# Perceiver block with a mixture-of-experts feed-forward: gates moved to each expert's output sum, router beside the up layers, halves of values by ScalarE and VectorE, another order of layers

### What is the reference?

```python
x = x + _L0_xattn_ref(_layernorm(x), ctx_1024, ctx_1024, ...)
x = x + _L0_attn_ref(_layernorm(x), ...)
x = x + _L0_ffn_ref(_layernorm(x), ...)

def _L0_ffn_ref(x, ...):                    # F = 2048, E = 8, K = 2
    nx = _ln(x, ln_g, ln_b)
    probs = softmax(nx @ router_w)
    w = probs * top2_mask; w = w / sum(w)
    h1 = _gelu(einsum('th,ehf->etf', nx, up_W) + up_b)
    i0, i1, i2 = [0, 4], [1, 5], [2, 6]
    s0 = _gelu(_ln(h1[i0] @ spec0_W + spec0_b, ln0_g, ln0_b))
    t1 = _gelu(h1[i1] @ spec1a_W + spec1a_b)
    s1 = _ln(t1 @ spec1b_W + spec1b_b, ln1_g, ln1_b)
    s2 = _gelu(h1[i2] @ spec2_W + spec2_b)
    h2 = h1.at[i0].set(s0).at[i1].set(s1).at[i2].set(s2)
    out_e = einsum('etf,efh->eth', h2, down_W) + down_b
    return einsum('eth,te->th', out_e, w) + x
```

### What was edited?

The order of layers becomes up0, up1, spec0, spec1a, spec1b, down0, up2, spec2, down2, up3, down1, down3. Each expert's down products are summed alone in PSUM, and VectorE adds them, times the expert's gate per row, to `x`. The gates are therefore not needed before the first down layer: the router's products, softmax and choice run beside up1, spec0 and spec1a, and no gate is spread over partitions. The two row norms ahead of the experts are worked out from one set of statistics. ScalarE reads an output tile twice and writes both the staging tile and the high part (VectorE makes one high part in four of an up layer, one in two of the applied norms), VectorE makes every low part, and Pool has no part in the loop. The steps of the norms sit after single chunks, scaling is apart from the variance, and the squares are summed with adds in place of strided reductions. The program of the halves is written out twice, with no loop over halves. The output leaves in two parts.

```diff
-    ("up0", "gelu", 4, "xn", "h1", 0, False),
-    ("spec0", "norm", 16, "h1", "pre", 0, True),
-    ("up1", "gelu", 4, "xn", "h1", 1, False),
-    ("spec1a", "gelu", 16, "h1", "h2", 1, False),
-    ("spec1b", "norm", 8, "h2", "pre", 1, True),
-    ("down0", "down", 16, "h1", "y", 0, False),
-    ("up2", "gelu", 4, "xn", "h2", 2, False),
-    ("spec2", "gelu", 16, "h2", "h1", 2, True),
-    ("down2", "down", 16, "h1", "y", 2, False),
...
+    ("up0", "gelu", 4, "xn", "h1", 0),
+    ("up1", "gelu", 4, "xn", "h2", 1),
+    ("spec0", "norm", 16, "h1", "pre", 0),
+    ("spec1a", "gelu", 16, "h2", "h1", 1),
+    ("spec1b", "norm", 8, "h1", "pre", 1),
+    ("down0", "down", 16, "h2", "y", 0),
+    ("up2", "gelu", 4, "xn", "h1", 2),
+    ("spec2", "gelu", 16, "h1", "h2", 2),
+    ("down2", "down", 16, "h2", "y", 2),
+    ("up3", "gelu", 4, "xn", "h2", 3),
+    ("down1", "down", 16, "h1", "y", 1),
+    ("down3", "down", 16, "h2", "y", 3),
...
+APPLY_IN = {"spec1b": "spec0", "down2": "spec1b"}
...
-    ("up1", "second"): ("mean", "spec0"), ("up1", "end"): ("squares", "spec0"),
-    ("spec1a", "four"): ("variance", "spec0"), ("spec1b", "spread"): ("apply", "spec0"),
-    ("down0", "second"): ("mean", "spec1b"), ("down0", "end"): ("squares", "spec1b"),
-    ("up2", "end"): ("variance", "spec1b"), ("spec2", "end"): ("apply", "spec1b"),
+    ("spec1a", 0): ("mean", "spec0"), ("spec1a", 1): ("squares", "spec0"),
+    ("spec1a", 3): ("variance", "spec0"), ("spec1a", 4): ("scale", "spec0"),
+    ("down0", 0): ("mean", "spec1b"), ("down0", 1): ("squares", "spec1b"),
+    ("down0", 3): ("variance", "spec1b"), ("spec2", "start"): ("scale", "spec1b"),
...
+        def vector_high(name, n):
+
+
+            return n % 2 == 1 if name in NORMS else name.startswith("up") and n % 4 == 3
...
-                    s.activation(stage[slot][:], f_ps[:, slot, 0:TOK], ACT.Gelu,
-                                 bias=bias).then_inc(f_read, 1)
+                    ins = s.activation(stage[slot][:], f_ps[:, slot, 0:TOK], ACT.Gelu, bias=bias)
+                    if not vector_high(name, n):
+                        ins = s.activation(one(hid[dst][0], q * (4 * per) + n),
+                                           f_ps[:, slot, 0:TOK], ACT.Gelu, bias=bias)
+                    ins.then_inc(f_read, 1)
...
-                if last:
-                    factor = one(gate, half * (E // 2) + e)
-                    v.tensor_tensor(high, tile, factor, ALU.mult)
-                    v.tensor_tensor(tile, tile, factor, ALU.mult).then_inc(h_hi_made, 1)
-                else:
-                    v.tensor_copy(high, tile).then_inc(h_hi_made, 1)
...
+            def low_tile(half, q, per_q, name, dst, n):
+
+                dve.wait_ge(f_read, at(half, TILES_HALF, q, per_q, FILL_BASE[name] + n + 1 + 4))
+                hi, lo = (one(t, q * per_q + n) for t in hid[dst])
+                if vector_high(name, n):
+                    link(v.tensor_copy(hi, stage[n % 4][:]))
+                v.tensor_tensor(lo, stage[n % 4][:], hi.bitcast(f32), ALU.subtract).then_inc(h_made, 1)
...
-                        v.tensor_reduce(sums[:, 1 + k], sq[k % 2][:].rearrange("p f t -> p t f"), AX,
-                                        ALU.add).then_inc(sq_summed, 1)
+                        if k == 0:
+                            v.tensor_copy(sq_total[:], sq[0][:]).then_inc(sq_added, 1)
+                        else:
+                            dve.wait_ge(sq_added, half * 8 + (4 * k0 + k))
+                            v.tensor_tensor(sq_total[:], sq_total[:], sq[k % 2][:], ALU.add)\
+                                .then_inc(sq_added, 1)
...
+            def add_expert(half, name, e, i):
...
+                v.scalar_tensor_tensor(x[:, i], y_ps[:, i], rt[:, 5, i, (E // 2) * half + e:(E // 2) * half + e + 1],
+                                       x[:, i], ALU.mult, ALU.add).then_inc(y_read, 1)
...
-            with pe.Fori(0, HALVES) as half:
-                for name, kind, kt, src, dst, e, last in LAYERS:
+            for half in range(HALVES):
+                for name, kind, kt, src, dst, e in LAYERS:
```

More of the change, by code:

```diff
@@ L44 @@
              "spec2": 16, "down0": 0, "down1": 0, "down2": 0, "down3": 0}
+DOWNS = [name for name, kind, *_ in LAYERS if kind == "down"]
 NORMS = ["spec0", "spec1b"]
-NORM_OUT = {"spec0": "h1", "spec1b": "h2"}
+NORM_OUT = {"spec0": "h2", "spec1b": "h1"}
+APPLY_IN = {"spec1b": "spec0", "down2": "spec1b"}
+LAST_READER = {"up0": ("down1", 1), "up1": ("down3", 1), "spec1a": ("spec0", 0), "norm spec0": ("spec1a", 0),
+               "up2": ("spec1b", 0), "spec2": ("down0", 0), "norm spec1b": ("spec2", 0), "up3": ("down2", 0)}
 STEPS = {
[4 rows of a table removed]
[4 rows of a table added]
 }
-NORM_AFTER = {layer: norm for (layer, _), (step, norm) in STEPS.items() if step == "apply"}
 def layer_chunks(name, kt):
@@ L310, in spread_tiles @@
         def spread_tiles(name, q, i):
-            if (name, "spread") not in STEPS:
+            if name not in APPLY_IN:
                 return ()
@@ L316, in spread_tiles, with hook, y_count @@
             return range(per * (4 * q + i), per * (4 * q + i + 1))
+        def hook(name, q, i):
+            return STEPS.get((name, 4 * q + i), (None, None)) if isinstance(q, int) else (None, None)
+        def vector_high(name, n):
+            return n % 2 == 1 if name in NORMS else name.startswith("up") and n % 4 == 3
+        def y_count(half, name):
+            return 2 + 2 * (half * len(DOWNS) + DOWNS.index(name))
         block = life.enter_context(nc.Block())
@@ L455, in _ @@
                 .then_inc(once("router_consts"), 1)
[L456 to L470, removed]
-                for name, kind, kt, src, dst, e, last in LAYERS:
[L472 to L481, removed]
+            deviations(2 * TT, "x2")
         @block.scalar
@@ L563, in _, with wait_free, apply @@
-            with act.Fori(0, HALVES) as half:
-                for name, kind, kt, src, dst, e, last in LAYERS:
-                    per = OUT_TILES[name] // layer_chunks(name, kt)
+            def wait_free(half, writer):
+                reader, back = LAST_READER[writer]
+                if half >= back:
+                    act.wait_ge(w_used, (half - back) * CHUNKS_HALF + CHUNK_BASE[reader] + CHUNKS[reader] + 4)
+            def apply(half, norm, n):
+                k0 = NORMS.index(norm)
+                act.wait_ge(scaled, half * 8 + 4 * k0 + n // 4 + 1)
+                act.wait_ge(h_made, half * TILES_HALF + STAGE_BASE[norm] + n + 1)
+                if n == 0:
+                    wait_free(half, "norm " + norm)
+                targets = [stage[n % 4][:], hid[NORM_OUT[norm]][0][:, n]]
+                for dst in targets[:1] if vector_high(norm, n) else targets:
+                    ins = s.activation(dst, pre[:, n], ACT.Gelu if k0 == 0 else ACT.Identity,
+                                       bias=column(f"ln{k0}_b", half, 0, 0, n),
+                                       scale=column(f"ln{k0}_g", half, 0, 0, n))
+                ins.then_inc(applied, 1)
@@ new lines, in squares @@
+            def squares(half, norm):
+                k0 = NORMS.index(norm)
+                for k in range(4):
+                    act.wait_ge(centred, half * 8 + (4 * k0 + k + 1))
+                    if k >= 2:
+                        act.wait_ge(sq_added, half * 8 + (4 * k0 + k - 1))
+                    s.activation(sq[k % 2][:], pre[:, 4 * k:4 * k + 4], ACT.Square).then_inc(sq_made, 1)
+            for half in range(HALVES):
+                for name, kind, kt, src, dst, e in LAYERS:
+                    per = OUT_TILES[name] // CHUNKS[name]
+                    if half == 0 and name == "spec0":
+                        act.wait_ge(once("logits_less_max"), 1)
+                        s.activation(rt[:, 1], rt[:, 0], ACT.Exp).then_inc(once("router_exp"), 1)
+                    if kind == "gelu":
+                        wait_free(half, name)
@@ L569, in _ @@
                             for n in spread_tiles(name, q, i):
-                                apply(half, 0, STEPS[name, "spread"][1], n)
+                                apply(half, APPLY_IN[name], n)
                             for j in range(per):
@@ L592, in _ @@
                                                  ACT.Identity, bias=bias).then_inc(f_read, 1)
[L593 to L606, removed]
+                            if not (half == HALVES - 1 and name == LAYERS[-1][0]):
+                                high(half, q, CHUNK_BASE[name] + 4, i)
+                            step, norm = hook(name, q, i)
+                            if step == "squares":
+                                squares(half, norm)
         @block.vector
@@ L883, in free @@
-            def free(half, dst, name):
-                order = [l[0] for l in LAYERS]
-                k = order.index(name)
-                readers = [l[0] for l in LAYERS if l[3] == dst]
-                before = [n for n in readers if order.index(n) <= k]
```

(123 more changed lines are left out.)

211 lines of the change are left out of this document (90 added, 121 removed).

### What did one profiled run look like?

How to read it: one execution, slowest core, us unless ns; L and a number is a source line. 1 busy time by engine, 2 the same in 40 slices (tenths; PEclk the granted TensorE clock), 3 DMA queues, 4 the chain that set the end, 5 groups by cost and what they waited for, 6 DMA issues and landing times.

```text
span 3093.6 us, 71184 instructions
## 1 busy us (share of the span) xinstructions
PE 2977.9 (96%) x28530; PEld 2344.2 (76%) x28530; DVE 1504.8 (49%) x2020; ACT 1418.1 (46%) x1277; POOL 1131.1 (37%) x856
## 2 busy tenths in 40 slices
PE   6999999999999999999999999976999999999998
PEld 4777777777777777777777777745998988999987
DVE  5333333333333333333333333346587766568877
ACT  1444444444444444444444444421445444455444
POOL 3444444444444444444444444311032423022332
PEclk8999999999999999999999999987999999999999
DMA  4100000110100000000000001001545445545443
GB/s 198 28 27 24 27 27 24 27 27 24 27 27 24 27 27 25 25 27 27 24 27 27 24 27 27 10 28 57 197 157 190 171 164 194 179 167 189 162 164 142
DMA packets 53229, 231.78 MB, mean 75 GB/s; under 512 B 6040, under 2 KB 6296, under 8 KB 31776
## 3 DMA queue, kind: packets, MB, share of 16 engines
q1 hardware_dynamic: 53152, 230.73, 22.2%
HBM read 230.19 MB, written 0.52 MB: 75 GB/s over the span
## 4 chain that ended last, share of the span: by engine, by line
PE 89%; DVE 5%; issue 2%; ACT 1%; DMA 1%; POOL 1%; ACTq 0%; DVEq 0%; SPq 0%; POOLq 0%
PE kv_ps L1024 37%; PE f_ps L1269 19%; PE o_ps L1070 12%; PE s_ps L1058 12%; PE y_ps L1256 4%; PE kv_ps L1045 3%; DVE stage L879 1%; PE pm L1138 1%; ACT w_hi L531 1%; DMA w_raw<-w_dram 1%; DVE h_hi L878 1%; DVE w_lo L624 0%; DVE sums L916 0%; POOL h_lo L466 0%; PE pm L1186 0%
## 5 line engine op out<-in xcount | busy, mean ns | idle before, releaser
L492 ACT ACTIVATE probs<-s_ps 128x2048 f32<-128x2048 f32 x392 | 737.7, 1882 | 720.8 <-PE s_ps L1058 720.8
L403 POOL TENSOR_TENSOR ctx_lo<-ctx_raw,ctx_hi 128x512 fp32r<-128x512 f32 x196 | 252.0, 1286 | 1118.5 <-DVE ctx_hi L665 1118.5
L413 POOL TENSOR_TENSOR k_var<-k_var,neg_half 128x16 f32<-128x16 f32 x196 | 571.2, 2914 | 15.5 <-POOL k_var L409 0.2
L466 POOL TENSOR_TENSOR h_lo<-stage,h_hi 128x256 f32 x240 | 256.8, 1084 | 698.6 <-DVE h_hi L881 396.5
L690 DVE TENSOR_TENSOR k_n<-k_centred,k_var 128x496 f32<-128x496 f32 x196 | 134.4, 686 | 711.6 <-POOL k_var L413 711.6
L624 DVE TENSOR_TENSOR w_lo<-w_raw,w_hi 128x2048 fp32r<-128x2048 f32 x164 | 381.8, 2331 | 170.3 <-ACT w_hi L531 169.6
L1269 PE MATMUL f_ps<-h_hi,w_hi 128*128 128x256 f32 x1536 | 429.1, 279 | 13.1 <-POOL h_lo L466 13.1
L1269 PE MATMUL f_ps<-h_lo,w_hi 128*128 128x256 f32 x1536 | 427.8, 278 | 0.0
L1269 PE MATMUL f_ps<-h_hi,w_lo 128*128 128x256 f32 x1536 | 427.7, 278 | 0.0
L1070 PE MATMUL o_ps<-probs,v_sb 128*32 128x256 f32 x6272 | 381.4, 384 | 0.1
L531 ACT ACTIVATE w_hi<-w_raw 128x2048 fp32r<-128x2048 f32 x164 | 313.1, 1912 | 134.3 <-DMA w_raw<-w_dram 91.1
(11 more groups left out here) (191 smaller groups left out, 5012.4 us busy)
## 6 DMA issues: line engine op xcount, KB each, us to landing
w_raw<-w_dram SPq DMA_DIRECT2D x160, 1024.0 KB, 4.8
ctx_raw<-ctx_dram SPq DMA_DIRECT2D x196, 256.0 KB, 2.6
qkv_w<-qkv_w_dram SPq DMA_DIRECT2D x1, 3072.0 KB, 12.9
bias_rows<-bias_rows_dram SPq DMA_DIRECT2D x1, 1280.0 KB, 16.5
wq<-wq_dram SPq DMA_DIRECT2D x1, 1024.0 KB, 5.4
wk_rows<-wk_dram SPq DMA_DIRECT2D x1, 1024.0 KB, 7.5
wv<-wv_dram SPq DMA_DIRECT2D x1, 1024.0 KB, 9.6
out_w<-out_w_dram SPq DMA_DIRECT2D x1, 1024.0 KB, 17.7
```

What stands on the lines that cost most here:

```text
L403: g.tensor_tensor(ctx_lo[r % 2][:], raw[r % 4][:], ctx_hi[r % 2][:].bitcast(f32), ALU.subtract).then_inc(ctx_lo_made, 1)
L413: g.tensor_tensor(k_var[:, 2], k_var[:, 1], neg_half[:].to_broadcast([P, H]), ALU.pow)\
L466: g.tensor_tensor(lo, stage[i][:], hi.bitcast(f32), ALU.subtract)\
L492: s.activation(probs[half][:], s_ps[:], ACT.Sigmoid).then_inc(probs_made, 1)
```

### How long did it take before?

| | |
|---|---|
| median of 3 runs | 3088.66 us (3084.19 to 3095.18) |
| the profiled execution | 3095.31 us, span 3093.6 us |
| PE busy | 2977.9 us (96%) |
| DVE busy | 1504.8 us (49%) |
| ACT busy | 1418.1 us (46%) |
| POOL busy | 1131.1 us (37%) |
| chain that ended last | PE 89%, DVE 5%, issue 2%, ACT 1%, DMA 1%, POOL 1% |
| `w_raw` loads | x160, 1024.0 KB, 4.8 us to landing |

### What happened to the run time?

New time over old: 0.9765, so faster.

The changed kernel takes 3021.61 us (median of 4, 3017.08 to 3023.51), the kernel before 3091.92 us (median of 4). The ratio on record is 0.9765, 95% interval 0.9742 to 0.9787 (the two medians alone give 0.9773): 2.3% faster, some 70 us. The forecast was 3031 us.

The account below looks back on a forecast made before the run. TensorE was taken to set the feed-forward's pace, its products unchanged in number. 3088.7 - 18.5 (ahead) - 37 (between products) - 2 (behind) gave about 3031 us, 8 times in 10 between 3010 and 3056.

Parts of the forecast that it names:

- The front: Ahead of the feed-forward's first product: router, gate spread, bias product and second statistics go, so it starts 18.5 us earlier.
- The loop: Between first and last feed-forward product: fewer direct dependences, no Pool step or gate multiplications; 37 us of about 71 back.
- undisturbed 873: TensorE time in us for the feed-forward's 6144 and 768 products without waits, as 697 + 176.
- The tail: Behind the last feed-forward product: the change gives about 2 us.

### Why the forecast held, and where it missed

The forecast was 3031 us, from 18.5 us at the front, 37 in the loop and 2 at the end. The kernel took 3021.6. Direction and mechanism held, and all three terms were too small, by 1.0, 4.5 and 4.5 us; 4.2 us more came from ahead of the changed code. The 37 us were given, not added up from parts, so that they came this close is partly luck.

**The main cause.** Of the 71.8 us between the two profiled executions 41.5 lie in the loop over the experts' layers, 19.5 ahead of it and 6.5 behind it. The loop over the experts' layers went from 944.1 to 902.6 us because TensorE hardly waits there any more: pauses between its products fell from 49.0 to 16.0 us, and time lost at the low clock behind them from 15.5 to 1.9. The largest part of that comes from the new way to split a tile, which takes work off VectorE. With the old way to split a tile put back (two products on VectorE in place of the gates, all high parts there, low parts by Pool) the loop took 930.8 us; with all high parts on VectorE and low parts by Pool but no products, 916.1; with the old order of layers and old places of the norm steps, 920.5; with old order, places and split together, 948.2. The old order alone, with the new places of the steps, gave 906.6: where the norm steps stand counts for more than the order of layers. As whole times, the medians of these five rose by 23.7, 10.7, 19.6, 46.9 and 9.0 us above the changed kernel's. Of the loop's figures, waits and low clock alone are 23.0 us for the old split and 8.9 for old order and places.

**The front: right (forecast 18.5, measured 19.5).** That the router, the spread of the gates and the second statistics stood alone in front of the first product was read from the timeline. With the router put back there, the stretch from the last add ahead of the feed-forward to its first product went from 8.6 to 22.1 us and the whole from 3021.6 to 3033.4. The other 6.0 us fit the spread (3.6) and the second statistics (2.9) in the timeline of before; they were not put back.

**The loop: right in kind, short by 4.5 us (forecast 37, measured 41.5).** The forecast left 34 us above the undisturbed 873, 8 of them for the norms' own products. Some 30 are left (902.6 against 872), but made up otherwise. The pauses come to 16.0, in which TensorE stood idle for some 5; the rest are the products of norms, router and bias. It had feared that ScalarE, with 5.2 us of work in an up chunk against TensorE's 5.4, would be late, and that 28 us of VectorE work in down0 would stall it and spec2. ScalarE was not late: up0, up1 and up3 of the second half took 21.8 us each, which is 192 x 0.1134. Down0 lost 2 us, 1.5 of them the norm's own products, and up2 1 to 2; at the start of spec2 there was no pause. VectorE was busy for 19.0 of the 23.9 us of down0 and 21.1 of the 23.0 of up2. And 12.4 us went to a slow pace of TensorE that no step of the forecast had.

**What was not priced: an engine's load per chunk.** The forecast named gate products and Pool as removed, but gave no number for them. In the run with the old split, an up3 chunk asks 7.0 us of VectorE (four tiles with products of 0.674 and 0.480 us, and 2.34 for the weights' low part) against 5.4 us of TensorE; that is a deficit of about 1.5 us in each such chunk, and the same sum from the kernel before (0.680, 0.536 and 2.333 us) gives 7.2. But in the kernel before the two up3 lost only 4.6 us together, where the run with the old split lost 16.3 in them: the load cost most where the new order puts it. Undoing the split cost about the same in either order (28.2 and 27.7 us), at different places. So these runs show what the split is worth with the rest around it, not that the kernel before lost the same time in up3.

**The low clock: seen, not split.** Before, each pause of 4.2 to 5.1 us was followed by products 213 ns apart in place of 113 (427 in place of 228 for 512 columns), which is the lower level of 1.2 GHz, and slices of 25 us show a granted clock of 0.86 to 0.93. Two waits of 2.6 and 2.8 us were followed by 12 and 16 such products, one of 3.3 us by a single one. The changed kernel's longest pause in the loop is 3.6 us, of which TensorE was idle for 1.7, and its clock stays at 1.00 from 2125 to 3000 us. So most long waits removed gave back more than their own length. The Trainium skill, "TensorE: Matmul & The Clock Gate", "HAM oscillation", says that a long enough wait between groups of products lets the clock fall, so that the next group starts at half rate; the trace agrees, with most of the 15.5 us above.

**The tail: missed (forecast 2, measured 6.5).** The kernel before split one more weight chunk that nobody read behind its last product, 1.91 us on ScalarE and 2.29 on VectorE, and then added 1024 elements per partition twice, 1.22 us each. All four are in the timeline of before; they were not added up. That this is the cause is read from the two traces; no run put the tail back alone.

**What stays open.** The two parts undone together give back all of the loop's gain, 45.6 us against 41.5, but a part of that is the slow pace, which went from 12.4 to 21.9 us and is 6.8 in the kernel before. Without it they explain 36.1 of 47.1. The other 11 us are open: squares by adds in place of strided reductions, halves written out and sums per expert were not undone. The trace points at the reductions: in up2 they hold VectorE for 7.5 us at a stretch and TensorE waits 4.1 us, in each half; with old order and places but the new adds it waited 2.8 there. The two parts also give the time back at other places than the kernel before lost it: with both undone 18.0 us are two waits ahead of down1, where the kernel before had 8.7, and ScalarE waits 37.8 us for raw weights, not 91.1. So the match of the two totals is partly luck. And the loop's figures are of one execution each; with the old split alone it was the slowest of four, by 10 us over the next. 4.2 us of the difference between the two profiled executions lie in the attention, whose code is the same, and are no effect of the change that these runs can show.

### What carries over to other kernels?

When one engine sets the pace, add up for each helper engine what it must do in one step of the ring, layer by layer, and compare it with that engine's step: a helper that is busy for half of the span can still be over 100% in one layer, and removing such work is worth more than its own time when the waits are long enough to lower the clock. Put long vector steps, such as those of a norm, where the layers around leave the vector engine free; with the old order, their place was worth more than the order itself. Then look behind the last product for work that prepares data nobody will read.

### What did the runs show of the hardware?

**Two paces of TensorE at one clock.** Products of 256 columns follow each other after 113.4 ns or after 117.8 ns, both with a granted clock of 1.00 and no idle time (223 and 215 products in a slice of 25 us). One pace holds on for hundreds of products and in these traces changes only at a pause: the 768 products of spec0 took 87.0 us in one half and 90.5 in the other, in the changed kernel in the first half, in the kernel before, where both halves run the same code, in the second. It cost from 6.8 us (before) to 21.9 us per execution. What picks the pace was not found; it blurs comparisons of a few microseconds.

**VectorE and Pool slow each other.** An add of two 128 x 256 tiles in SBUF took 0.42 us in the kernel without Pool and 0.51 to 0.52 us in the kernels with it, and a low part of 128 x 2048 took 2.29 us against 2.33 to 2.36. These are means of two sizes: with the old split put back, the adds beside which Pool did nothing took 0.43 us (32 of them), those mostly beside a busy Pool 0.76 (17). The Trainium skill, "GPSIMD Engine Reference", Key points, says that Pool shares its SBUF interfaces with VectorE and contends with VectorE instructions that have two SBUF inputs; the trace agrees, with these numbers. So Pool's help with low parts was partly paid for by VectorE. Pool pays more: its low parts of 128 x 256 took 0.74 us in the median, but all that took over 1.5 us (33 of 240 in the kernel before, up to 6.2 us) lay beside a low part of a weight chunk on VectorE, and in the run with the old split all 31 of them ended 0.6 us behind the end of one. The longest wait of that run's up3 goes back to one of 4.6 us.
